# Turning the next layer's rows inside the current layer's tail, and two node stages written out by groups

## What was changed

In block 0's node stage the rows are no longer arranged by VectorE: five transposes read the accumulators directly and five matmuls of up to 256 columns with weights in zero-padded blocks mix them; statistics and normalization come five windows at a time, and GpSimd gets 7 rounds instead of 10. The two stages of an attention layer are one: GpSimd and ScalarE make HS in five pieces at its start, and of T most pairs of windows for the next layer are scaled, turned and split in the last three windows of the current layer (AHEAD_SPANS); layers 1, 2 and 3 make 3, 2 and 2 of their 13 pairs themselves, layer 0 all. In block 3's node stage the loop over groups of four windows is written out with a group of lead, statistics over the nodes are taken as chunks come, and the last part runs by groups and by fives.

```diff
-WITH_NODES = 10
+WITH_NODES = 7
 WITH_NORMS = 6
 LOWS = 4
 PIECE = 1600
 ORDER = [j // 2 + W // 2 * (j % 2) + j % 2 for j in range(W)]
+NPAIRS = -(-W // 2)
+HEAD_PAIRS = [list(range(NPAIRS)), [5, 6, 12], [11, 12], [11, 12]]
+AHEAD_SPANS = [[], [(0, 10), (14, 24)], [(0, 22)], [(0, 22)]]
+FIRST_CHUNKS = [list(range(8)), [0, 1, 2, 5, 6, 3, 4, 7], list(range(8)), list(range(8))]
+HALVES = 5
+AHEAD = 4
...
+                def turns(w):
+                    wait_pos(pe, moved, w - 2)
+                    for c in range(5):
+                        last = nc.tensor.transpose(turn_ps(w)[:, c * P:(c + 1) * P],
+                                                   ACC[:, w * ACW + c * P:w * ACW + (c + 1) * P], self.ident[:])
                     last.then_inc(turned, 1)
 
-                def mix_window(w, k):
+                def mix(w):
                     pe.wait_ge(moved, w + 1)
                     wait_pos(pe, resid, w - 1)
-                    for c in range(4):
-                        last = nc.tensor.matmul(ps[:, 2 + k, c * MUL:(c + 1) * MUL], turn[:, k, c * P:(c + 1) * P],
-                                                wgt[:, min(c, 1), :], start=True, stop=True)
+                    for c, lo, hi in ((4, 0, 4), (3, 0, 3), (2, 0, 2), (0, 0, 2), (1, 2, 4)):
+                        last = nc.tensor.matmul(ps[:, 6 + w % 2, lo * MUL:hi * MUL],
+                                                turn[:, w % 3, c * P:(c + 1) * P],
+                                                wgt[:, c, lo:hi, :].rearrange("p c o -> p (c o)"), start=c == 4,
+                                                stop=c == 1)
                     last.then_inc(mixed, 1)
 
-                turn_window(0, 0)
-                for_pairs(pe, lambda w, k: (turn_window(w + 1, 1 - k), mix_window(w, k)))
-                mix_window(W - 1, 0)
+                turns(0)
+                turns(1)
+                pe.wait_ge(loaded, 160)
+                pe.wait_ge(scaled, 1)
+                for w in range(W):
+                    if w + 2 < W:
+                        turns(w + 2)
+                    mix(w)
...
+                for w in range(W):
+                    residual(w)
+                    if w:
+                        statistics(w - 1)
+                    if w and w % 5 == 0:
+                        variances(w // 5 - 1)
+                    if w >= 9 and w % 5 == 4:
+                        normed(w // 5 - 1)
+                statistics(W - 1)
+                variances(fives - 1)
+                normed(fives - 1)
...
+            def scale_pair(dve, j, i, rows, norms, turns, signal):
+
+                if j >= 6:
+                    dve.wait_ge(turns, j - 5)
+                for x, w in enumerate(members(i)):
+                    last = nc.vector.tensor_scalar(rows[:, 2 * (j % 6) + x, :], H[:, w, :], norms[:, w:w + 1], None,
+                                                   ALU.mult)
+                last.then_inc(signal, 1)
+
+            def turn_pair(pe, j, i, rows, base, ready, freed, signal):
+
+                pe.wait_ge(ready, j + 1)
+                if j >= 4:
+                    pe.wait_ge(freed, j - 3)
+                for x, w in enumerate(members(i)):
+                    for t in range(2):
+                        last = nc.tensor.transpose(pair_ps(base + j % 4, i)[:, t, x * P:(x + 1) * P],
+                                                   rows[:, 2 * (j % 6) + x, t * P:(t + 1) * P], self.ident[:])
+                last.then_inc(signal, 1)
+
+            def high_pair(act, j, i, base, ready, signal):
+
+                act.wait_ge(ready, j + 1)
+                nc.scalar.activation(pair_of(T[0], i), pair_ps(base + j % 4, i), ACT.Copy,
+                                     scale=SN).then_inc(signal, 1)
+
+            def low_pair(dve, j, i, base, ready, signal):
+
+                dve.wait_ge(ready, j + 1)
+                nc.vector.scalar_tensor_tensor(pair_of(T[1], i), pair_ps(base + j % 4, i), SN, pair_of(T[0], i),
+                                               ALU.mult, ALU.subtract).then_inc(signal, 1)
...
+                def head(j):
+
+                    turn_pair(pe, j, late[j], hn, 4, scaled, t_low, turned)
+
+                def tail(j):
+
+                    if j == 0:
+                        pe.wait_ge(logits, NSC * W)
+                    turn_pair(pe, j, ahead_pairs[j], next_hn, 0, next_scaled, next_low, next_turned)
+
                 def scores(w):
                     for c in range(NSC):
+                        f = c
+                        if isinstance(w, int) and w == 0:
+                            f = FIRST_CHUNKS[layer][c]
+                            if c == 4 and layer:
+                                for j in range(len(late)):
+                                    head(j)
+                            if c >= 4 or layer == 0:
+                                need = [j for j, i in enumerate(late) if 2 * i * P < (f + 1) * SC
+                                        and (2 * i + 2) * P > f * SC]
+                                if need or layer:
+                                    pe.wait_ge(t_low, len(late) if layer else need[-1] + 1)
...
+                def mix(w, k, turns=()):
+                    if isinstance(w, int) and w == 0:
+                        pe.wait_ge(h_low, HALVES)
                     pe.wait_ge(turned_in, 32 * (w + 1))
                     wait_pos(pe, done, w - 1)
                     for t in range(W):
+                        if t == W // 2:
+                            for j in turns:
+                                tail(j)
...
                 scores(0)
                 scores(1)
                 run(pe, window_part, W - 3)
                 window_part(W - 3, 0)
+                for j in range(len(ahead_pairs))[0:4]:
+                    tail(j)
                 window_part(W - 2, 1, ahead=False)
-                window_part(W - 1, 0, ahead=False)
+                for j in range(len(ahead_pairs))[4:8]:
+                    tail(j)
+                window_part(W - 1, 0, ahead=False, turns=range(len(ahead_pairs))[8:])
...
+                if layer == 0:
+                    self.late_pairs(pool, tick, range(WITH_NODES, WITH_NODES + WITH_NORMS))
+                for h in range(HALVES):
+                    five = slice(h * W // HALVES, (h + 1) * W // HALVES)
+                    pool.wait_ge(h_high, h + 1)
+                    nc.gpsimd.tensor_tensor(HS[1][:, five, :], H[:, five, :], HS[0][:, five, :],
+                                            ALU.subtract).then_inc(h_low, 1)
...
+                for j in range(min(AHEAD, len(late))):
+                    scale_pair(dve, j, late[j], hn, norm, turned, scaled)
+                for j, i in enumerate(late):
+                    if j + AHEAD < len(late):
+                        scale_pair(dve, j + AHEAD, late[j + AHEAD], hn, norm, turned, scaled)
+                    low_pair(dve, j, i, 4, t_high, t_low)
...
                 for part in range(LOWS):
                     low(W - 1, 0, part)
+                next_lows(range(len(ahead_pairs))[0:4])
+                for j in range(len(ahead_pairs))[6:8]:
+                    next_scale(j)
                 places_part(W - 1, 0)
                 invert(W - 1, 0)
                 finish(W - 2, 1)
+                for j in range(len(ahead_pairs))[8:]:
+                    next_scale(j)
+                next_lows(range(len(ahead_pairs))[4:])
                 finish(W - 1, 0)
...
+                for c, (lo, m) in enumerate(CH):
+                    dve.wait_ge(r2, 2 * c + 2)
+                    for h in range(2):
+                        last = nc.vector.bn_stats(bst[:, h, c, :], Z[:, h, lo:lo + m])
+                last.then_inc(bstats, 1)
...
+                for w in range(W):
+                    residual(w)
+                    if w:
+                        statistics(w - 1)
+                    if w and w % 5 == 0:
+                        variances(w // 5 - 1)
+                    if w >= 7 and w % 5 == 2:
+                        shifts(w // 5 - 1)
+                statistics(W - 1)
+                variances(fives - 1)
+                shifts(fives - 1)
...
+                turns(0)
+                turns(1)
+                pe.wait_ge(weights_in, 96)
+                first(0)
+                for g in range(len(GROUPS)):
+                    if g + 2 <= last_group:
+                        turns(g + 2)
+                    if g + 1 <= last_group:
+                        first(g + 1)
+                    second(g)
...
+                def rectify(g):
+                    w, m = GROUPS[g]
                     for h in range(2):
-                        nc.scalar.activation(zr[:, k, h, :], Z[:, h, bass.ds(w * P, P)], ACT.Relu,
-                                             bias=shf[:, h:h + 1], scale=mul[:, h:h + 1]).then_inc(act_done, 1)
-                for_pairs(act, relu)
-                relu(W - 1, 0)
-                scalar_part(act)
```

(227 more changed lines are left out.)

184 lines of the change are left out of this document (94 added, 90 removed).

## The computation

```python
# 3125 nodes x 256, 50000 edges sorted by dst; four blocks, each x = layernorm(x + block(x))
# block 0: messages per edge (64-wide mixes w_00_0, w_11_0, w_01_1, w_10_1), summed by dst
# block 1: four attention layers
for i in range(4):
    h_norm = h * rsqrt(sum(h * h, -1, keepdims=True) + 1e-16)
    logits = betas[i] * sum(h_norm[src] * h_norm[dst], -1)
    ex = exp(logits - segment_max(logits, dst)[dst])
    alpha = ex / (segment_sum(ex, dst)[dst] + 1e-16)
    h = relu(segment_sum(alpha[:, None] * h[src], dst))
# block 2: an MLP per node on x, the mean of edge_attr_64 by src, and u
# block 3
e = edge_attr @ W_edge + b_edge
h = (1 + eps) * x + segment_sum(relu(x[src] + e), dst)
h = relu(h @ W1 + b1) @ W2 + b2
h = relu((h - mean(h, 0)) * rsqrt(var(h, 0) + 1e-5) * gamma + beta)
x = layernorm(x + h)
```

## Baseline

| | |
|---|---|
| time, median of 3 | 4167.99 us (4167.18 to 4178.88) |
| profiled execution, and its span | 4168.8 us, 4167.1 us |
| busy: TensorE, VectorE, ScalarE, GpSimd | 80%, 67%, 42%, 57% |
| granted TensorE clock, 950-1000, 1000-1050, 1050-1100 us | 0.50, 0.50, 0.50 |
| the same, 1250-1350 and 1725-1765 us | 0.88, 0.53 |
| the same, 4042-4108, 4108-4139 and 4139-4168 us | 0.97, 0.54, 0.50 |
| share of the 16 DMA engines, 1250-1350 and 1600-1650 us | 1.01, 0.91 |
| TensorE busy in 1600-1650 us | 31.97 of 50 us |
| 64-column and 128-column matmuls (L774, L766), mean of one | 409 ns, 434 ns |
| GpSimd's first and last scatter of late_pairs | 912.0 us, 1610.1 us |

### Profiler output for the unedited kernel

How to read it: one execution, slowest core, us unless ns; L and a number is a source line. 1 busy time by engine, 2 the same in 40 slices (tenths; PEclk the granted TensorE clock), 3 DMA queues, 4 the chain that set the end, 5 groups by cost and what they waited for, 6 DMA issues and landing times. The chain is left out here.

```text
span 4167.1 us, 71780 instructions
## 1 busy us (share of the span) xinstructions
PE 3348.2 (80%) x19165; PEld 2328.6 (56%) x19165; DVE 2794.7 (67%) x6285; ACT 1758.4 (42%) x3318; POOL 2359.0 (57%) x1869
## 2 busy tenths in 40 slices
PE   2889899875278887789996899958999696877764
PEld 1555555544145554467774677735777454555542
DVE  7556566534367775588895888858888466666644
ACT  2778777751355554333333333323333221222223
POOL 2677777763777773135555355553555515777740
PEclk9999999975588888799997999979999898999997
DMA  9633333341389997399994999939999805555550
GB/s 384 192 80 75 74 80 74 83 36 0 93 204 226 223 221 189 82 215 227 232 233 67 219 230 230 231 62 213 233 230 229 151 6 160 158 158 158 158 84 31
DMA packets 1185256, 649.15 MB, mean 156 GB/s; under 512 B 964818, under 2 KB 1143164, under 8 KB 1181500
## 3 DMA queue, kind: packets, MB, share of 16 engines
q1 hardware_dynamic: 1020268, 516.54, 50.3%
q0 software_dynamic: 164816, 130.66, 18.8%
HBM read 371.08 MB, written 112.07 MB: 116 GB/s over the span
## 5 line engine op out<-in xcount | busy, mean ns | idle before, releaser
L1170 POOL DMA_INDIRECT sums<-l_total,l_place x450 | 742.3, 1650 | 705.0 <-issue 383.3
L1053 PE MATMUL ps<-Thi 128*128 128x400 f16 x1600 | 566.0, 354 | 201.2 <-DVE l_L L1210 170.0
L1072 PE MATMUL ps<-Hhi,l_PThi 128*128 128x256 f16 x2500 | 686.0, 274 | 6.3 <-DMA l_PTlo<-l_elo 6.3
L1072 PE MATMUL ps<-Hlo,l_PThi 128*128 128x256 f16 x2500 | 686.0, 274 | 0.0
L1072 PE MATMUL ps<-Hhi,l_PTlo 128*128 128x256 f16 x2500 | 685.8, 274 | 0.0
L1053 PE MATMUL ps<-Tlo,Thi 128*128 128x400 f16 x1600 | 565.5, 353 | 0.0
L291 POOL DMA_INDIRECT counts<-times,cell x280 | 479.8, 1713 | 151.2 <-issue 78.3
L1053 PE MATMUL ps<-Thi,Tlo 128*128 128x400 f16 x1600 | 563.1, 352 | 0.0
L407 POOL DMA_INDIRECT rows<-in_x_blocks,rec x440 | 423.8, 963 | 230.3 <-issue 116.9
L525 PE MATMUL ps<-prod,oh 128*128 128x512 f32 x880 | 506.6, 659 | 26.2 <-ACT prod L470 14.0
L1210 DVE SCALAR_TENSOR_TENSOR l_L<-ps,betas,l_L 128x400 f32<-128x400 f32 x800 | 479.6, 630 | 63.6 <-DMA l_L<-counts 22.4
(11 more groups left out here) (236 smaller groups left out, 5885.5 us busy)
## 6 DMA issues: line engine op xcount, KB each, us to landing
l_L<-counts SPq DMA_DIRECT2D x100, 1600.0 KB
counts<-zeros SPq DMA_DIRECT2D x25, 1600.0 KB, 9.5
counts<-l_L SPq DMA_DIRECT2D x25, 1600.0 KB, 5.9
l_ids<-in_ids SPq DMA_DIRECT2D x75, 384.0 KB
h_attr<-in_attr SPq DMA_DIRECT2D x220, 128.0 KB
l_attr<-in_attr SPq DMA_DIRECT2D x75, 192.0 KB
sums<-l_total,l_place POOLq DMA_INDIRECT x450
rows<-in_x_blocks,rec POOLq DMA_INDIRECT x440
```

The source lines that it names most:

```text
L1053: last = nc.tensor.matmul(ps[:, c % 4, 0:SC], T[a][:, t, q], T[b][:, t, cols], start=(t, a, b) == (0, 0, 0), stop=(t, a) == (1, 1))
L1072: last = nc.tensor.matmul(ps[:, 6 + k, 0:D], PT[a][:, k, t, :], HS[b][:, t, :], start=(t, a, b) == (0, 0, 0), stop=(t, a) == (W - 1, 1))
L1170: pool.indirect_dma_start(out=self.io["sums"], out_offset=bass.IndirectOffsetOnAxis(ap=place[:, k, q:q + 1], axis=0), in_=total[:, k, q, : ...
```

## Timing with the edit

Faster: a run takes 4.1% less time than it did.

The changed kernel takes 3993.99 us (median of 5, 3992.76 to 4012.44) against 4167.99 us: the ratio is 0.9591 with a 95% interval of 0.9568 to 0.9615, 174 us less. Forecast were 4018 us, 3975 to 4065 us.

What follows compares the result with a forecast made beforehand. The prediction took waits between engines at the seams as the bound, with GpSimd's scatters pacing block 0 and layer 0. Savings of 80, 35 and 35 us, together 150 us, gave 4018 us, range 3975 to 4065 us.

Steps and rivals of the forecast that it cites:

- 80 at the seams between attention layers: From a layer's last square to the next's first long exponential: 27 us saved per seam, three seams, 80 us.
- 35 in block 0 and layer 0: Block 0's node stage and layer 0: only what GpSimd's idle time shrinks by comes through, taken as 35 us.
- 35 in block 3's nodes: Block 3's node stage: 12 us from overlap, 7 from statistics, 16 from the last part, sum 35 us.
- 36 us per seam that only make T and HS: Layer 0 to 1: 36 of 55 us only make T and HS; most moves into the last three windows.
- the earlier start of counts and scores: At the seams: the change lets counts and the first scores start at once; no size of its own.
- let the tail grow a little: At the seams: the tail of the layer ahead grows a little, within the 27 us taken per seam.
- GpSimd's 280 scatters of late_pairs pace this stretch: Block 0 and layer 0: 280 scatters from 912 to 1610 us set the pace; about 20 us of GpSimd's gap remain.
- 75 us for it: Block 0's node stage falls from some 140 us to perhaps 75 us.
- The strongest way to slower: Wide matmuls stay at 0.50 clock, three moved rounds delay layer 0 by 27 us, tails pay for turns: 4195 us; slower 0.02.
- Overlapped groups: Block 3's nodes: groups take 10 us each, about 2 us lost to alternating engines; overlap gives 12 of 65 us.
- statistics taken as chunks come: Block 3's nodes: statistics between last bias and first rectification go from 9 us to 2, counted as 7 us.
- the last part by fives: Block 3's end: 34 us to the last square root and 17 more become about 35 us, counted as 16 us.

## Review

### Why the prediction was right, and what was sized wrong

The forecast, 4018 us with a range of 3975 to 4065 us, held the 3994 us measured. It was a sum of three terms, 150 us: 80 at the seams between attention layers, 35 in block 0 and layer 0, 35 in block 3's nodes. The traces differ by 156 us, the medians by 174 us.

**The main cause is the seams between the attention layers.** A seam is the stretch from one layer's last square to the next layer's first long exponential. From last square to last square, layers 1, 2 and 3 became 36.4, 22.7 and 35.9 us shorter: 95 us of the 156. Forecast were 80. The prediction saw 36 us per seam that only make T and HS, let most of that move into the last three windows of the layer ahead, and named the earlier start of counts and scores beside it. The first of these carries less than a quarter. With the stages joined and every turn back at the head of its layer, the kernel took 4018.4 us and the three layers still gained 72.9 of the 95 us; the turns in the tails bring the other 22 us. Nor is it mainly the missing barrier that brings the 72.9. With the turns at the head, the high parts of T took 11.1 us at each seam where they had taken 31.8 us, which is 20.7 us; what follows, up to the first long exponential, became 6.4 us shorter. So the larger part is that making T became quick, and the prediction had no term for that: the head turns pairs of windows instead of single ones, with four banks in flight instead of two, and HS is made behind the turns and no longer between them. Which of these three does how much, and what the higher granted clock adds (0.79 from 1698 to 1710 us, before 0.56 from 1723 to 1761 us), no run separates. The forecast of 27 us per seam lies near the 26.5 us that the head alone gave at the first seam, by another way than the one forecast: that is luck. The prediction also let the tail grow a little; it did not: from the last long exponential to the last square pass 25.3, 30.4 and 30.1 us in layers 0, 1 and 2, before 28.0, 30.8 and 30.0 us.

**Layer 2 gained less, in part because its start waits for GpSimd.** At the end of layer 1 GpSimd's scatters of sums end behind the last square. Its timeline after, the last scatter of layer 1 and the first instruction of layer 2:

```profile
2188.68 1.57 POOL L1258 DMA_INDIRECT sums<-l_total,l_place  x1 [0.30 <-issue]
2195.81 0.10 POOL L1239 MEMSET l_floor<- 128x1 f32 x1 [5.56 <-POOLq L147]
```

The last square is over at 2175.8 us, so the barrier waited for GpSimd: from the square to the table load of layer 2's first norm pass 20.8 us, before 14.1 us. With all turns at the head they were 20.0 us, so it is not the turns in the tail that do this. It is half of what layer 2 fell behind layer 1: its windows, from the first to the last long exponential, also took 427.7 us instead of 421.3 us (in layer 1 422.2 and 423.0 us), and why is not shown.

**Layer 0: the mechanism held for the kernel after, less for the one before.** The prediction said that GpSimd's 280 scatters of late_pairs pace this stretch, so that little of an earlier start comes through: 35 us. It was 21 us in the changed kernel's trace, and 30 and 33 us in two others, with all turns at the head and with block 3's stage put back. The size came near although its working did not hold. The prediction had GpSimd's ten rounds end near 994 us and its gap shrink from 59 to 20 us; in the trace of before they ended at 986 us, and the gap fell from 68 to 22 us (986.0 to 1054.2 us before, 962.5 to 984.6 us after). Of these 46 us the last scatter kept 18 (30 and 34 in the two others): a round took 7.4 us in the node stage, but behind the gap, where three rounds more now lie, 9.3 us before, 9.7 us after and 9.4 to 9.5 us in the two others. Why those became slower is not shown.

Nor were the windows before paced by scatters until near their end: their loads came every 22 us, and one step was 39 us; of their waits 39 us were for scatters. After, it is 206 us: the first load comes 122 us earlier (1120.05 and 997.75 us), and the windows overtake the scatters. With the scatters sent to a table that nobody waits for, as many and as late (to 1588 us), layer 0's last square came 109.5 us earlier and the kernel took 3910.3 us. In five traces that keep the wait (before, after, all turns at the head, either node stage put back) the last square lies 110 to 114 us behind the start of the last scatter, though the first load moves between 997 and 1120 us; without it, 5 us. So the wait costs the changed kernel 84 us (3994 less 3910.3), most of what the earlier start had freed. Most of the scatters' 683 us is GpSimd's own time for them: 493 us busy and 81 us between two of them; 66 us are waits of a round for the one before. The Trainium skill's page "DMA: Bandwidth & Descriptors", section "Rules for kernel authors", gives a reason for these waits: an accumulating DMA reads its destination and writes it later, and must wait for the semaphore of an earlier one on the same bytes; no run here tried it without.

**Block 0's node stage was sized well and the clock was the open risk.** The prediction took 75 us for it; from the first scatter to the first instruction of the next stage pass 67 us (910.8 to 977.4), before 135 us (912.0 to 1047.3). The strongest way to slower assumed that the five wide matmuls stay at the 0.50 clock. Stretches of the stage (us; TensorE busy, weight loads, VectorE, ScalarE, GpSimd; granted clock, DMA share, GB/s), before:

```profile
950.00:1000.00 50.00, 29.27 (x132) 27.21 (x131) 15.84 (x77) 5.95 (x11) 30.22 (x20) 0.50 0.17 0
```

and after:

```profile
930.00:970.00 40.00, 40.00 (x305) 38.92 (x304) 25.00 (x101) 15.52 (x24) 27.31 (x18) 1.00 0.20 1
```

TensorE was busy without a gap and was granted the full 2.4 GHz; before, with 29 of 50 us busy, it ran at 1.2 GHz. The Trainium skill's page "TensorE: Matmul & The Clock Gate", section "What's actually happening", says that the throttled state is the default and activity releases it; these two rows agree. Yet of the 69 us saved here some 20 are hidden behind the scatters: with the old stage and its ten rounds put back the kernel took 4041.9 us, 48 us more.

**Block 3: 35 us forecast, 39.8 us measured.** Overlapped groups gave 12 us as forecast (first copy to last bias 65.4 to 53.4 us), statistics taken as chunks come 7 us as forecast, the last part by fives 19 us instead of 16 (51.4 to 32.6 us), and 2 us came from the start, which no longer waits for all weights and which the sum had left out. With only this stage put back the kernel took 4042.6 us, 49 us more; 38 of them lie in this stretch of its trace, and where the other 10 lie is open.

### What to carry to other kernels

When an early stage is made shorter, ask what the next one waits for besides its start: here windows that could begin 122 us earlier met scatters that had not moved as far, and the layer ended 21 us earlier. Before work is moved into the tail of the stage ahead, make it quick where it stands: at each seam the turns went from 31.8 to 11.1 us at the head, what follows them became 6.4 us shorter, and the tails brought 22 us over three seams. A queue's list of what it waited for shows which of two producers holds it, before and after, better than the busy shares do.

### What the runs showed of the hardware that was not expected

Layer 0's windows did not slow the scatters when nothing held them: the last scatter started at 1588.1 us with windows every 22 us, and at 1576 to 1592 us in three traces with as many rounds and held windows. And a node stage of float32 transposes and matmuls of at most 256 columns was granted the clock 1.00 with TensorE busy for 40 of 40 us, where the one before was granted 0.50 with 29 of 50 us; a window of 832 columns and five transposes took 2.0 us, where 256 columns and four transposes had taken 4.6 us. How much of that is the clock and how much the deeper pipeline, no run separates.

VectorE's scaling of one window before the turns (128x256, the same line of the kernel before) took 740 ns on average at the second seam, where GpSimd subtracted for HS beside it, and 386 ns in layer 0's first stage, where GpSimd only issued scatters; the 25 high parts took 31.9 and 27.2 us there. At the head of the joined stage, with the subtractions behind the turns, a scaling took 346 ns.
